# One in_proj product with the conv taps added on ScalarE and VectorE, and work moved at both ends of a four-block kernel

## What was changed

- The `in_proj` product is made once per half and channel group. ScalarE multiplies it by the last tap and adds the bias, and VectorE adds the three other taps with `scalar_tensor_tensor`. The products scaled by taps on GpSimd, their transposes and the pads of `ctxT` go; the copies of `lnxT` go from VectorE to ScalarE.
- The order of attention, step sizes and gate in the start is changed on TensorE, ScalarE and VectorE; the second `inverse_root` on GpSimd comes earlier.
- The last pair rounded in the loop (`LOOP_LAST`) is finished behind the loop, between the norm and the ranks; the row numbers (`own_row`) are placed earlier; the chunks of routed rows are 2, 2, 2, 1, 1 tiles in place of 1, 2, 2, 2, 1; the products `shT` and two additions of the last weights come behind the chunks on VectorE.
- In the last two of the 7 units VectorE makes the subtraction that GpSimd made; the shared expert's last sums on TensorE come ahead of the last two units' transposes.

```diff
-        last_v = banks("last_v", [0, 1, 2, 3])
+        last_v = banks("last_v", [1, 2, 3, 7])
...
-        ipk = carve(EC * DC * DM).rearrange("p (c k d) -> p c k d", c=EC, k=DC)
-        ctxT = carve(B * (L + DC)).rearrange("p (b l) -> p b l", b=B)
-        ipkT = carve(EC * DC * P).rearrange("p (c k d) -> p c k d", c=EC, k=DC)
+        ctxT = carve(B * L).rearrange("p (b l) -> p b l", b=B)
+        ipwT = carve(EC * P).rearrange("p (c e) -> p c e", c=EC)
+        at[0] = max(at[0], 4 * EC * HALF)
...
-        XCHUNKS = [1] + [2] * ((TT - 2) // 2) + [1]
+        XCHUNKS = [2] * ((TT - 2) // 2) + [1, 1]
...
+        POOL_SUBS = NU - 2
...
+        LOOP_LAST = PAIRS_W - WLATE - 1
...
-            def convolution(c, h):
-                pe.wait_ge(first_a.emptied, first_a.count(f"ipkT{c}"))
-                pe.wait_ge(ctx_pad, 1)
-                bank = first_a.take(pe, f"conv{c}{h}")
-                for k in range(DC):
-                    mm = nc.tensor.matmul(bank, ipkT[:, c, k, :], ctxT[:, 2 * h:2 * h + 2, k:k + L],
-                                          start=(k == 0), stop=(k == DC - 1))
-                mm.then_inc(first_a.filled, 1)
+            def projection(c, h):
+                pe.wait_ge(first_a.emptied, first_a.count("ipwT"))
+                bank = early_v.take(pe, f"conv{c}{h}")
+                nc.tensor.matmul(bank, ipwT[:, c, :], ctxT[:, 2 * h:2 * h + 2, :], start=True, stop=True).then_inc(early_v.filled, 1)
...
-                bank = early_v.take(pe, f"lnxT{b}")
+                bank = early_a.take(pe, f"lnxT{b}")
...
-                mm.then_inc(early_v.filled, 1)
...
+                pe.wait_ge(early_a.emptied, early_a.count(f"lnxT{b}"))
...
-                pe.wait_ge(early_v.emptied, early_v.count(f"lnxT{b}"))
...
-            pe.wait_ge(ipk_ready, 1)
+            pe.wait_ge(ld["ipw"], 16)
+            bank = first_a.take(pe, "ipwT")
...
-                bank = first_a.take(pe, f"ipkT{c}")
-                for k in range(DC):
-                    mm = nc.tensor.transpose(bank[:, k * P:(k + 1) * P], ipk[:, c, k, :], identf[:])
-                mm.then_inc(first_a.filled, 1)
+                mm = nc.tensor.transpose(bank[:, c * P:(c + 1) * P], ipw[:, c, :], identf[:])
+            mm.then_inc(first_a.filled, 1)
...
-            convolution(0, 0)
+            projection(0, 0)
+            projection(1, 0)
+            energy(2)
+            energy(3)
+            normed_transposed(0)
+            normed_transposed(1)
...
-            energy(2)
-            convolution(0, 1)
...
-            energy(3)
-            convolution(1, 0)
-            for b in range(B):
-                normed_transposed(b)
-            convolution(1, 1)
+            projection(0, 1)
+            projection(1, 1)
+            mixed(0)
+            mixed(1)
+            normed_transposed(2)
+            normed_transposed(3)
...
-            for b in range(B):
-                mixed(b)
-            for h in range(NHALF):
-                step_sizes_low(h)
+            step_sizes_low(0)
+            mixed(2)
+            mixed(3)
+            step_sizes_low(1)
...
-            step_sizes(1)
-            weights_transposed(1, early_a)
-            gate_rows(0)
-            gate_rows(1)
-            input_states(1)
-            gate_rows(2)
-            gate_rows(3)
+            for b in range(B):
+                gate_rows(b)
...
+            weights_transposed(1, early_a)
+            step_sizes(1)
...
+            input_states(1)
...
-            while done_w < PAIRS_W - WLATE:
-                weights_transposed(done_w, hid_a)
-                done_w += 1
+                if done_w < LOOP_LAST and begun(done_w) + WLAG < s:
+                    weights_transposed(done_w, hid_a)
+                    done_w += 1
...
+            weights_transposed(LOOP_LAST, late_a)
...
+            def shared(b):
+                bank = last_v.take(pe, f"shared{b}")
+                for t in range(2):
+                    for k in range(HC):
+                        mm = nc.tensor.matmul(bank[:, t * H:(t + 1) * H], shT[:, k, (2 * b + t) * P:(2 * b + t + 1) * P],
+                                              swT[1][:, k, :], start=(k == 0), stop=(k == HC - 1))
+                mm.then_inc(last_v.filled, 1)
...
+                if k >= NU:
+                    pe.wait_ge(up_v.emptied, NU - 1)
+                    pe.wait_ge(up_g.emptied, len(up_g.turn) - 1)
+                    shared(2 * (k - NU))
+                    shared(2 * (k - NU) + 1)
...
-            pe.wait_ge(up_v.emptied, NU)
...
-            def take_conv(c, h):
-                nc.scalar.activation(u[:, c, h * HALF:(h + 1) * HALF], empty(first_a, f"conv{c}{h}"), ACT.Identity,
-                                     bias=cb[:, c:c + 1]).then_inc(first_a.emptied, 1)
+            def last_tap(c, h):
...
+                nc.scalar.activation(u[:, c, h * HALF:(h + 1) * HALF], empty(early_v, f"conv{c}{h}"), ACT.Identity,
+                                     scale=cw[:, c, DC - 1:DC], bias=cb[:, c:c + 1]).then_inc(tap_ready, 1)
...
+            def take_lnxT(b):
+                nc.scalar.copy(lnxT[:, b, :, :], four(empty(early_a, f"lnxT{b}"))).then_inc(early_a.emptied, 1)
...
-            for c in range(EC):
-                nc.scalar.copy(ipkT[:, c, :, :], empty(first_a, f"ipkT{c}").rearrange("p (k e) -> p k e", k=DC)).then_inc(first_a.emptied, 1)
+            nc.scalar.copy(ipwT, empty(first_a, "ipwT")[:, 0:EC * P].rearrange("p (c e) -> p c e", c=EC)).then_inc(first_a.emptied, 1)
...
-            take_conv(0, 0)
+            act.wait_ge(ld["cw"], 16)
+            last_tap(0, 0)
+            last_tap(1, 0)
+            take_lnxT(0)
+            take_lnxT(1)
...
+            take_attT(1)
...
-            take_conv(0, 1)
-            take_attT(1)
...
-            take_conv(1, 0)
-            take_conv(1, 1)
+            last_tap(0, 1)
+            last_tap(1, 1)
+            take_lnxT(2)
+            take_lnxT(3)
...
+                act.wait_ge(early_v.emptied, early_v.count(f"conv{EC - 1}{h}"))
...
+            def take_step_sizes(h):
...
-            take_w(1, early_a)
...
+            take_step_sizes(0)
...
+            take_w(1, early_a)
+            take_step_sizes(1)
...
+            act.wait_ge(shift_ready, 1)
+            nc.scalar.activation(r8[1][:], r8[1][:], ACT.Exp).then_inc(gexp_ready, 1)
...
-            act.wait_ge(shift_ready, 1)
-            nc.scalar.activation(r8[1][:], r8[1][:], ACT.Exp).then_inc(gexp_ready, 1)
...
+            act.wait_ge(own_ready, 1)
+            act.wait_ge(wv_ready, PAIRS_W - 1)
+            nc.scalar.copy(xq[:, :, :, H:HR].bitcast(F32).rearrange("p t k o -> p (t k o)"), own_row[:]).then_inc(own_placed, 1)
+            take_w(LOOP_LAST, late_a)
...
-            act.wait_ge(own_ready, 1)
-            act.wait_ge(wv_ready, PAIRS_W)
-            nc.scalar.copy(xq[:, :, :, H:HR].bitcast(F32).rearrange("p t k o -> p (t k o)"), own_row[:]).then_inc(own_placed, 1)
...
-            v.memset(ctxT[:, :, 0:DC - 1], 0.0).then_inc(ctx_pad, 1)
-            def take_lnxT(b):
-                v.tensor_copy(lnxT[:, b, :, :], empty(early_v, f"lnxT{b}").rearrange("p (c t) -> p c t", c=HC)).then_inc(early_v.emptied, 1)
+            def other_taps(c, h, taps):
...
+                z = empty(early_v, f"conv{c}{h}").rearrange("p (b l) -> p b l", b=BH)
+                uu = u[:, c, h * HALF:(h + 1) * HALF].rearrange("p (b l) -> p b l", b=BH)
+                dve.wait_ge(tap_ready, taps)
+                for k in range(DC - 1):
+                    back = DC - 1 - k
+                    ins = v.scalar_tensor_tensor(uu[:, :, back:L], z[:, :, 0:L - back], cw[:, c, k:k + 1], uu[:, :, back:L], ALU.mult, ALU.add)
+                    if k < DC - 2:
+                        link(ins)
+                ins.then_inc(early_v.emptied, 1)
...
+            dve.wait_ge(ld["cw"], 16)
+            other_taps(0, 0, 1)
...
+            other_taps(1, 0, 2)
...
-            for b in range(B):
-                take_lnxT(b)
-            weight_scales(1)
+            other_taps(0, 1, 3)
+            other_taps(1, 1, 4)
...
-            weight_grids(1)
+            weight_scales(1)
...
+                if b == 2:
+                    weight_grids(1)
...
-            split_input_states(1).then_inc(bc_ready, 1)
...
-            dve.wait_ge(w_ready, 1)
-            dve.wait_ge(first_a.emptied, first_a.count("dt11"))
-            v.tensor_scalar(delta[:], pw[:], 1.0, None, ALU.add).then_inc(w1_ready, 1)
-            dve.wait_ge(w1_ready, 1)
-            weight_clip(2)
...
+            weight_clip(2)
+            dve.wait_ge(w_ready, 1)
+            dve.wait_ge(first_a.emptied, first_a.count("dt11"))
+            v.tensor_scalar(delta[:], pw[:], 1.0, None, ALU.add).then_inc(w1_ready, 1)
+            split_input_states(1).then_inc(bc_ready, 1)
+            dve.wait_ge(w1_ready, 1)
...
-                    weight_clip(PAIRS_W - WLATE - 1)
...
+            weight_clip(LOOP_LAST)
...
```

(114 more changed lines are left out.)

## What the kernel has to compute

```python
def xattn0(f, ctx):                  # f = layernorm(x)
    q = ctx @ Wq.T + bq;  k = ctx @ Wk.T + bk
    att = softmax(q @ k.T)
    return einsum('bln,bmn->blm', f, att)
def ssm(ctx, z):                     # z = layernorm(x); state size 16, 4 conv taps
    x = einsum('ed,bld->bel', in_proj_w, ctx)
    xp = pad(x, 3 zeros ahead)
    u = silu(depthwise_conv(xp, conv_w) + conv_b)
    dt_lo, Bm, Cm = split(x_proj_w @ u)
    delta = softplus(dt_proj_w @ dt_lo + dt_proj_b)
    # per step of time: state = state * exp(delta * A) + delta * u * B;  y = state . C
    return (y + D * u) * silu(z)
def moe1(x):                         # x = layernorm(x), top 2 of 8 experts
    routed = fp8(x * top_scores) -> silu(h1) * h3 -> fp8 -> @ fp8(w2)
    shared = silu(x @ sw1.T) * (x @ sw3.T) @ sw2.T
    return shared + routed_sum
x = x + xattn0(ln(x), ctx); x = x + moe0(ln(x)); x = x + ssm(ctx, ln(x)); x = x + moe1(ln(x))
```

## Where the time went without the edit

| | |
|---|---|
| time, median of 3 runs | 437.55 us (436.76 to 438.4) |
| the profiled execution: its own time, its span | 438.79 us, 437.0 us |
| VectorE (DVE) busy | 361.7 us (83%) |
| TensorE (PE) busy | 286.3 us (66%) |
| GpSimd (POOL) busy | 196.9 us (45%) |
| ScalarE (ACT) busy | 174.1 us (40%) |
| first scan of the loop starts | 92.20 us |
| last routed row tile scattered, start | 347.89 us |
| last `chosen_out` scatter, start | 422.51 us |

### Profiler output for the unedited kernel

One profiled execution on the slowest core, in us unless ns is written; L12 is line 12 of the kernel. 1 busy time (PEld: TensorE's weight loads), 2 busy tenths in 40 slices (PEclk: granted clock), 3 DMA queues, 4 the chain that ended last, 5 costly groups with the idle time before them and its releaser, 6 DMA issues. The chain is left out here.

```text
span 437.0 us, 4967 instructions
## 1 busy us (share of the span) xinstructions
PE 286.3 (66%) x1662; PEld 220.6 (50%) x1662; DVE 361.7 (83%) x542; ACT 174.1 (40%) x268; POOL 196.9 (45%) x142
## 2 busy tenths in 40 slices
PE   4997986325969979988988523638780056554381
PEld 2554545114759969977987313538330044342260
DVE  0927769899999987998999999795899769999326
ACT  6532467160854474657566000514010036532310
POOL 5442454581334342424243871131017682588860
PEclk9999976555899998999999555555696559985568
DMA  7995200015104562557310310020001141011208
GB/s 179 363 316 66 96 2 0 25 60 187 43 27 145 213 218 84 174 202 265 98 50 24 120 48 0 2 72 0 1 6 48 43 109 38 14 48 58 72 7 285
DMA packets 37434, 41.61 MB, mean 95 GB/s; under 512 B 4328, under 2 KB 33057, under 8 KB 37410
## 3 DMA queue, kind: packets, MB, share of 16 engines
q1 hardware_dynamic: 34978, 36.04, 26.7%
q0 software_dynamic: 2432, 5.26, 3.6%
HBM read 31.83 MB, written 10.51 MB: 97 GB/s over the span
## 5 line engine op out<-in xcount | busy, mean ns | idle before, releaser
L1211 DVE TENSOR_TENSOR_SCAN early<-early 128x1024 f32<-128x1024 f32 x27 | 61.7, 2285 | 0.0
L571 PE MATMUL psum<-bc,sel 96*128 96x512 bf16 x64 | 27.9, 445 | 38.7 <-DVE early L1218 24.4
L659 PE MATMUL psum<-xdT,ring 128*128 128x160 f32 x256 | 45.7, 305 | 4.5 <-ACT hT L966 4.3
L672 PE MATMUL psum<-hT,ring 128*128 128x160 f32 x256 | 46.4, 308 | 2.6 <-ACT xdT L970 2.4
L1218 DVE TENSOR_TENSOR early<-psum,early 128x1024 f32<-128x1024 f32 x32 | 38.7, 1210 | 7.4 <-PE psum L580 6.6
L580 PE MATMUL psum<-identf,early 128*128 128x128 f32 x256 | 40.4, 310 | 5.9 <-DVE early L1218 5.9
L659 PEld LDWEIGHTS psum<-xdT,ring 128*128 128x128 f32 x256 | 39.7, 193 | 6.0 <-ACT hT L966 4.8
L580 PEld LDWEIGHTS psum<-identf,early 128*128 128x128 f32 x256 | 36.4, 163 | 10.5 <-DVE early L1218 6.3
L672 PEld LDWEIGHTS psum<-hT,ring 128*128 128x128 f32 x256 | 39.1, 195 | 3.9 <-ACT w13T L907 2.8
L1203 DVE TENSOR_TENSOR early<-psum,du 128x1024 f32<-128x1024 f32 x32 | 38.8, 1215 | 0.0
L895 ACT ACTIVATE early<-delta,aneg 128x510 f32<-128x510 f32 x54 | 34.4, 709 | 7.4 <-DVE spare L1313 7.3
(11 more groups left out here) (269 smaller groups left out, 694.3 us busy)
## 6 DMA issues: line engine op xcount, KB each, us to landing
ring<-in_L_ffn_wi_dram SPq DMA_DIRECT2D x8, 1024.0 KB, 8.5
ring<-in_L_ffn_wo_dram SPq DMA_DIRECT2D x8, 1024.0 KB, 5.7
wraw<-in_L_ffn_w_dram SPq DMA_DIRECT2D x7, 512.0 KB, 3.7
early<-in_L_ffn_w_dram SPq DMA_DIRECT2D x5, 512.0 KB, 3.5
ring<-chosen_out SPq DMA_DIRECT2D x8, 256.0 KB, 4.4
routed<-zeros SPq DMA_DIRECT2D x1, 1548.0 KB, 17.1
u<-routed SPq DMA_DIRECT2D x5, 258.0 KB, 3.1
dispatched<-zeros SPq DMA_DIRECT2D x1, 1280.0 KB, 14.3
```

The costliest lines, as they stand in the source:

```text
L571: nc.tensor.matmul(bank, sel[:, n if which == "B" else NS + n, :], bc3[:, h * HALF:(h + 1) * HALF], start=True, stop=True).then_inc(bc_v.f ...
L659: mm = nc.tensor.matmul(hidden.bank[:, j * CAP:(j + 1) * CAP], ring_wi[e % 2][:, c, i * P:(i + 1) * P], xdT[:, c, e * CAP:(e + 1) * CAP], ...
L672: mm = nc.tensor.matmul(outputs.bank[:, c * CAP:(c + 1) * CAP], ring_wo[e % 2][:, k, c * P:(c + 1) * P], hT[:, e % 2, k, :], start=(k == 0 ...
L1211: v.tensor_tensor_scan(flat(hst[s % 2]), flat(dA[s % NDA]), flat(dbu[s % 2]), 0.0, ALU.mult, ALU.add).then_inc(scan_done, 1)
```

## Expected

Ahead of the loop TensorE's convolution and VectorE's second norm were taken as bounds, inside it VectorE. The terms 9.5 + 3.5 + 4.5 - 1 = 16.5 us gave 421 us, range 414 to 429 us.

## Timing with the edit

Change in run time: -2.6%.

| | before | after |
|---|---|---|
| median | 437.4 us (436.76 to 438.4, 4 runs) | 425.51 us (424.78 to 428.66, 4 runs) |
| ratio, 95% interval | | 0.974 (0.9686 to 0.9794) |
| profiled execution: time, span | 438.79, 437.0 us | 424.78, 422.8 us |
| VectorE busy | 361.7 us | 361.2 us |
| TensorE busy | 286.3 us | 276.4 us |

The change made the kernel faster by 11.9 us by the medians; the two profiled executions lie 14.0 us apart. The forecast was 421 us, range 414 to 429 us. The time is inside the range, but the terms of the sum do not hold: the largest one is missing and another stage paid. The busy time of VectorE hardly fell, but two things hide in it: the twelve additions of taps cost 8.9 us, and additions of expert rows and norms that GpSimd had stretched became shorter by 3.9 and 3.2 us.

What follows compares the result with a forecast made beforehand.

Steps and rivals of the forecast that it cites:

- The start: Ahead of the loop: twelve of sixteen products removed, added work falling mostly into VectorE's waits; first drive from 89.92 to about 80.5 us, 9.5 us gained.
- The loop: Inside the loop: nothing changes but one clip, and VectorE still bounds it; no gain counted.
- Behind the last scan: Behind the loop: the last pair's transposes no longer precede the z transposes, VectorE's norm holds instead; 3.5 of 5.1 us gained.
- The scatter: Routed rows: row numbers placed early, four products out of the chunks; scatters start earlier and end with the last chunk; 4.5 us gained.
- The last units: GpSimd spared 3.3 us of subtractions, but shared sums stand ahead of the last two units' transposes; 1 us lost.

## Review

### Why the prediction was right in its time and wrong in its largest step

The main cause of the 11.9 us is the pair of weights that had been rounded in the last steps of the loop and was moved behind it. With this pair alone put back into the loop the kernel took 430.86 us instead of 425.51 us (ratio to the kernel before 0.9871 against 0.974; the difference of the ratios, of 437 us, is 5.7 us). The regrouped scatter of the routed rows is the second part, 2.6 us; both put back gave 434.55 us, 8.1 us of the gain by the ratios.

**The start, forecast as 9.5 us gained, gained nothing.** This is the step that failed. The forecast counted the work taken from TensorE and the waits of VectorE, and took it that work moved into waits makes the stage shorter, without asking what the waits would stand behind in the new order. The first scan stood at 92.20 us before and at 92.37 us after, and the kernel with the old start put back took 424.63 us, no more than the 425.51 us of the changed one. TensorE did finish early: the first two additions of the attention result start at 36.44 us, where the first stood at 44.67 us. Then the order takes it back. The waits of VectorE after the change, in us in total, times, longest:

```profile
DVE x_rows L1277 <- PE psum L465: 8.6, 1, 8.6
...
DVE wm L1212 <- POOL wv L1615: 3.9, 1, 3.9
```

VectorE waits 8.55 us for the third attention product, because TensorE has the low step sizes of the first half in front of it, waits 3.04 us for their Silu and makes them for 3.25 us. The norm still starts 4.2 us earlier, but VectorE then meets the next wait, 3.9 us for a scaling on GpSimd that now stands behind the norm in GpSimd's order; the rounding behind it starts at 62.49 us, against 62.82 us before. Last, the second half of the step sizes stands behind the gate, and the gate's products took 6.83 us, at half clock, against 4.20 us before and 3.64 us with the old start put back. VectorE waits 1.69 us for the exponential of these step sizes and adds to it at 75.83 us, against 72.56 us before. From the norm to the first scan the changed kernel takes 36.36 us, the kernel before 31.96 us: this is where the 4.2 us went. With the third and fourth attention products put ahead of the low step sizes, two lines of order, the first scan came at 86.29 us and the kernel took 419.92 us. So the order of one engine's queue held the start back. How much of these 6 us the saved products are worth is not shown, since the old start was not run with a better order of its own.

**The loop, forecast as unchanged, gained 5.5 us in the traces.** That was missed. 3.94 us of it are the pair's: three additions of 128x256 with both tensor inputs in SBUF, which took 3.28 us (two) and 2.00 us (one) beside two GpSimd additions of the weights' rounding, and 0.86 and 0.47 us without them. The Trainium skill, "SBUF — State Buffer", section "Who interferes with whom", states that a VectorE instruction with two SBUF inputs contends with a GpSimd instruction that reads SBUF. The trace agrees: each stretched addition ended within 0.3 us of the end of a GpSimd operation. This was in the chain of waits of the kernel before (`DVE x_rows`, 3.19 us for two), and two of the same additions 11 us later took 0.77 us; the forecast did not compare them. The other 1.6 us lie in one step near 160 us: from scan to scan it took 10.25 us before and 8.64 us in all seven other traces. VectorE waited 4.25 us there for TensorE, against 2.65 us after the change; TensorE had begun the expert products of this step later, at 161.74 against 160.36 us, and ran the transposes that VectorE waits for partly at the lower clock (1.65 against 1.04 us). Nothing in the change points there. Of the same kind is a step near 200 us, which took 7.01 us in the kernels with the old start and with the old scatter put back and 5.34 us in the others, with the same loop. So this part belongs to the single execution and not to the change, as far as is shown.

**Behind the last scan, forecast 3.5 us, measured 4.15 us.** The mechanism was right: the transposes and copies of the last pair stood in front of the transposes of the normed rows `z`. Part of it was again an operation stretched by GpSimd: the norm of eight tiles took 4.27 us beside a GpSimd multiplication and takes 2.65 us now. But moving the pair costs 1.9 us ahead of the expert table (30.69 us in this stretch, 28.76 us with the pair put back), where VectorE now waits 1.46 us for that pair's GpSimd work. The forecast had neither.

**The scatter, forecast 4.5 us, measured 2.57 us** from the expert table to the last routed scatter. The mechanism was right, the size not: the forecast let the scatters end with the last chunk. They did not. The last chunk was done at 330.5 us, but when the third was done at 323.2 us GpSimd still had eight scatters to issue, and the last of them started at 333.46 us; several took 1.34 us and more instead of 0.96 us. GpSimd, not VectorE, sets the end of this stage. It did so before as well: there the last chunk was done at 344.5 us and the last scatter started at 347.89 us.

**The last units, forecast as a loss of 1 us, came out at 0.6 us gained from the first to the last scatter of their rows.** The cost that the forecast named is there: the shared sums (5.75 and 3.69 us on TensorE) stand in front of the last two units' transposes, and once the scatters of the units ahead are issued, at 399 us, GpSimd waits 2.33 us and later 0.83 us for rows. Without the subtractions (3.3 us) GpSimd still ends earlier. In the six traces with the new units this stretch took 44.76 to 46.37 us, in the two with the old ones 46.93 and 46.95 us, so the term had the wrong sign. With this part put back the time was 428.28 us; this run's interval overlaps that of the changed kernel, so by the times neither nothing nor 2.6 us is excluded.

**Sum.** 16.5 us were forecast and 11.9 us measured. The missed 9.5 us of the start were in part made up by gains in the loop that the forecast had not counted, so the time in the range is in part luck. Some 3 us of the gain lie neither in the pair nor in the scatter. Part of them can be the last units, above. Another part stands between the first product with `z` and the expert table, where the kernel with pair and scatter both put back took 28.76 us against 33.07 us before. 1.6 us of this are the last norm: it took 4.17 us before, beside a GpSimd scaling of weights, and 2.58 to 2.67 us in all seven traces in which GpSimd waits for the norm first. This wait is part of the change, but no run took it out. The other 2.7 us come from the start of the second gate's products on: the products took 6.83 us before, with VectorE waiting, and 3.73 us there. But their level of the clock isn't set by the change alone: the changed kernel took 3.73 us (granted clock 0.97), and the one with only the scatter put back, the same code up to that point, 6.84 us (0.50). How much of the gain this is stays open.

### What to carry to other kernels

Work taken off one engine of a stage pays only if the next product that another engine waits for moves up; after such a change read the longest wait of the stage again and ask what stands in front of it in the queue. An operation that takes twice its usual time in the chain of waits is a cost of what runs beside it: compare its mean by form, then move the neighbour, not the operation. Check a sum by its stretches, not by its total, since here a miss of 9.5 us and one of 5.5 us the other way partly covered each other.

### What the runs showed of the hardware

- Two GpSimd additions of 128x1024 stretched three VectorE additions of 128x256 from 1.33 us to 5.27 us together, and one GpSimd multiplication stretched a norm of eight tiles from 2.65 us to 4.27 us, and another norm from 2.67 to 4.17 us; in each a single tile took 2.0 us in place of 0.4 us. The GpSimd operations themselves took 2.13 and 2.19 us there, as elsewhere.
- The same 32 gate products behind the loop took 3.73 us in five of the eight kernels traced and 6.83 or 6.84 us in three, about the ratio of TensorE's two clock levels, 2.4 and 1.2 GHz; the granted clock was 0.97 in the changed kernel and 0.50 before. In the changed kernel (3.73 us) and in the one with the scatter put back (6.84 us) the code up to them is the same. The Trainium skill, "TensorE: Matmul & The Clock Gate", section "What's actually happening", states that the lower level is the default and that activity lifts it; the traces here agree in the start: the first gate's products took 6.83 us in all five kernels with the changed order, where TensorE had waited 3.04 us for the Silu and 2.12 us for the norm ahead of them (2.13 us in one), and 3.85 us with the two attention products moved ahead, where its waits after the same transposes and for the norm were 0.23 and 0.40 us.
- Among the five kernels with the same start, the first scan began between 92.25 and 94.79 us, so a difference of 1 or 2 us in one pair of profiles proves nothing there. The loop, the same in all but the last pair, took 1.6 us longer in three of the eight traces, at two different steps.
